# Four of 32 gathered columns per chunk fetched by one-hot matmuls instead of indirect DMA, and gelus a step ahead, in a graph and mixture-of-experts kernel

### What is the reference?

```python
def ffn(x, ...):                       # x [6250, 256], 4 experts, top 2
    h = (x @ W_gat).reshape(M, 4, 4)                   # 16 numbers a node
    src, dst = edge_index + self loops                 # 131072 edges
    e = leaky_relu(a_src[src] + a_dst[dst], 0.2)       # 4 heads
    ee = exp(e - segment_max(e, dst)[dst])
    alpha = ee / segment_sum(ee, dst)[dst]
    scores = layernorm(segment_sum(h[src] * alpha, dst) + b_gat).mean(heads)
    w = softmax(top_k(scores, 2))
    return sum(g[e] * (gelu(x @ W1[e] + b1[e]) @ W2[e] + b2[e]) for e in range(4))
```

### What does the change do?

In chunks 1 to 28 the last four columns, in chunks 29 to 31 the last eight, are no longer gathered by GpSimd. A table of all 49 x 128 node rows, split into three bf16 parts, is kept in SBUF. For a column, `lanes` holds each edge's source partition in every partition (stored once to DRAM and read back with a broadcast), VectorE compares it with the partition number (`chosen`, one-hot), TensorE multiplies it with the table in two halves of 500 and 480 columns, three products each summed in PSUM, and VectorE multiplies by the one-hot of the node tile (`of_tile`) and sums over the 49 tiles into `got`. The second layer's accumulator `po` shrinks from four banks to two, to make room for `pk`. VectorE handles chunk q and then the evictions of step q, where before it handled chunk q + 1 and then the evictions of step q. ScalarE does the gelus of step q + 1 in step q.

```diff
--- before.py
+++ after.py
@@ -30,6 +30,7 @@
 EXPERTS, HIDDEN = 4, 512
 FFN_BLOCK = 7
 Y_SLOTS = 3
+PICKED, PICKED_LATE = 4, 8
 V_ROW = 2 * (P + 1)
 KV_EARLY = 39
 GATHERED_EARLY = 2
@@ -88,6 +89,22 @@
             back(t - 1, i - 1 if s == 0 else i, 1 - s)
     in_pairs(eng, count, step)
     back(count - 1, (count - 1) // 2, (count - 1) % 2)
+
+
+def picked(g, c):
+
+    if g is GNN or c == 0:
+        return 0
+    return PICKED if c <= NT // FFN_BLOCK * EXPERTS else PICKED_LATE
+
+
+def picked_before(c):
+    return sum(picked(FFN, k) for k in range(c))
+
+
+def landed(g, c):
+
+    return 16 * sum(g.chunk - picked(g, k) for k in range(c % g.slots, c + 1, g.slots))
 
 
 def at(a, n):
@@ -1212,7 +1229,7 @@
                     pool.wait_ge(weighed, c - (SLOTS - 1))
                     if g is GNN:
                         pool.wait_ge(last_weighed, c - (SLOTS - 1))
-                for t in range(T):
+                for t in range(T - picked(g, c)):
                     column = c * T + t
                     pool.indirect_dma_start(
                         out=got[:, u, t, :], out_offset=None, in_=self.row_dram[g.name][:, :],
@@ -1229,7 +1246,7 @@
                 dve.memset(neg[:, W:W + T], 0.0).then_inc(neg_clear, 1)
 
             def logits_sum(dve, c, i, u):
-                dve.wait_ge(gathered[u], i * (16 * T) + 16 * T)
+                dve.wait_ge(gathered[u], landed(g, c))
                 dve.tensor_tensor(e[:, :, 1:T + 1], got[:, u, :, C:C + H].rearrange("p t h -> p h t"), ed[:, :, at(c * T, T)], ALU.add)
                 dve.tensor_copy(e[:, :, 0:1], m[:, (u - 1) % SLOTS, :, T:T + 1])
 
...
@@ -2044,12 +2061,30 @@
             b1, b2 = self.sb(here, "b1", [P, EXPERTS, FT]), self.sb(here, "b2", [P, EXPERTS, D])
             hid_even = self.sb(here, "hid", [P, FT, B * P])
             yrow = self.found[:, :].rearrange("p (t d) -> p t d", d=D)
-            ph, po = self.ps(here, "ph", [P, 4, 512]), self.ps(here, "po", [P, 4, 512])
+            ph, po, pk = self.ps(here, "ph", [P, 4, 512]), self.ps(here, "po", [P, 2, 512]), self.ps(here, "pk", [P, 2, 512])
             names = ("w_loaded", "hid_made", "hid_ready", "out_made", "out_used", "room_free")
             w_loaded, hid_made, hid_ready, out_made, out_used, room_free = (self.sem(here, n) for n in names)
+            R, T, MOST = FFN.row, FFN.chunk, max(PICKED, PICKED_LATE)
+            columns = picked_before(FFN.chunks)
+            halves = ((0, (NT + 1) // 2), ((NT + 1) // 2, NT))
+            place = self.sb(here, "place", [P, 2, columns])
+            turned = self.sb(here, "turned", [P, 2, P], BF16)
+            lanes = self.sb(here, "lanes", [P, MOST * P], BF16)
+            of_tile = self.sb(here, "of_tile", [P, MOST, NT])
+            lanes_dram = self.dram("picked_lanes", [columns, P], BF16)
+            names = ("place_ready", "place_turned", "turned_ready", "lanes_out", "chosen_ready", "pick_made", "pick_used")
+            place_ready, place_turned, turned_ready, lanes_out, chosen_ready, pick_made, pick_used = (self.sem(here, n) for n in names)
+            lanes_in = self.sem(here, "lanes_in")
             y_out = self.sem(here, "y_out")
-            edge = self.chunk_parts(FFN, here, fin, finm, self.gather_parts(FFN, here, here))
-            begun = self.starts_parts(FFN, here, po[:, 3, 0:P], po[:, 3, P:2 * P])
+            parts = self.gather_parts(FFN, here, here)
+            got = parts.got
+            edge = self.chunk_parts(FFN, here, fin, finm, parts)
+            begun = self.starts_parts(FFN, here, pk[:, 0, 0:P], pk[:, 0, P:2 * P])
+            place_i = begun.same[:, 0:2 * columns].bitcast(I32).rearrange("p (k c) -> p k c", k=2)
+            table = begun.room[:, FT * B * P:].bitcast(BF16)[:, 0:3 * NT * R].rearrange("p (n t r) -> p n t r", n=3, r=R)
+            masked = begun.same[:, 0:NT * R].rearrange("p (t r) -> p t r", r=R)
+            spare = begun.ramp[:, 0:NT * R].rearrange("p (t r) -> p t r", r=R)
+            chosen = begun.ramp.bitcast(BF16)[:, 0:2 * MOST * P].rearrange("p (s n) -> p s n", s=2)
             hid = (hid_even, begun.room[:, 0:FT * B * P].rearrange("p (f n) -> p f n", f=FT))
             by_tile = self.y_dram.rearrange("(t p) e d -> p t e d", p=P)
             block = here.enter_context(nc.Block())
@@ -2058,6 +2093,11 @@
 
                 for q in range(steps):
                     step(q % blocks, q // blocks, q, q % 2)
+
+            def of_pair(c, k):
+
+                n = picked(FFN, c)
+                return range(k * n // BANKS, (k + 1) * n // BANKS)
 
             @block.gpsimd
             def _(pool):
...
@@ -2075,14 +2115,31 @@
                         sp.dma_start(b1[:, e, f:f + 1], io["L0_ffn_b1"][e, f * P:(f + 1) * P].rearrange("(p a) -> p a", a=1)) \
                           .then_inc(w_loaded, 16)
 
-                edge.sp_store(sp, 0, 0)
+                for n, a in enumerate(range(0, columns, P)):
+                    b = min(a + P, columns)
+                    sp.wait_ge(turned_ready, n + 1)
+                    sp.dma_start(lanes_dram[a:b, :], turned[0:b - a, n, :]).then_inc(lanes_out, 16)
+                sp.wait_ge(lanes_out, 16 * ((columns + P - 1) // P))
+
+                def load_lanes(c):
+                    if c >= FFN.chunks:
+                        return
+                    if c > 1:
+                        sp.wait_ge(chosen_ready, c - 1)
+                    n = picked(FFN, c)
+                    sp.dma_start(lanes[:, 0:n * P],
+                                 lanes_dram[at(picked_before(c), n), :].rearrange("c p -> (c p)").partition_broadcast(P)) \
+                      .then_inc(lanes_in, 16)
+                load_lanes(1)
 
                 def step(b, e, q, s):
-                    edge.sp_store(sp, q + 1, 1 - s)
+                    load_lanes(q + 2)
+                    edge.sp_store(sp, q, s)
                     sp.wait_ge(out_used, q * BANKS + BANKS)
                     sp.dma_start(by_tile[:, at(b * B, B), e, :], yrow[:, :, :]).then_inc(y_out, 16)
                 walk(step)
-                for c in range(steps + 1, FFN.chunks):
+                for c in range(steps, FFN.chunks):
+                    load_lanes(c + 2)
                     edge.sp_store(sp, c, c % 2)
                 edge.sp_end(sp)
                 begun.sp_end(sp)
@@ -2090,7 +2147,25 @@
 
             @block.tensor
             def _(pe):
+                pe.wait_ge(place_ready, 1)
+                for n, a in enumerate(range(0, columns, P)):
+                    b = min(a + P, columns)
+                    mm = pe.transpose(pk[0:b - a, 1, n * P:(n + 1) * P], place[:, 0, a:b], self.ident[:, :])
+                mm.then_inc(place_turned, 1)
                 pe.wait_ge(w_loaded, 16 * EXPERTS * (3 + FT))
+
+                def pick(c, j):
+
+                    for a, (t0, t1) in enumerate(halves):
+                        h = (picked_before(c) + j) * 2 + a
+                        if a == 0 and j == 0:
+                            pe.wait_ge(chosen_ready, c)
+                        if h >= 2:
+                            pe.wait_ge(pick_used, h - 1)
+                        for n in range(3):
+                            mm = pe.matmul(pk[:, a, 0:(t1 - t0) * R], chosen[:, c % 2, j * P:(j + 1) * P],
+                                           table[:, n, t0:t1, :].rearrange("p t r -> p (t r)"), start=(n == 0), stop=(n == 2))
+                        mm.then_inc(pick_made, 1)
 
                 def first_layer(b, e, q, f, half):
                     if half == 0 and not (q == 0 and f < 2):
@@ -2103,9 +2178,10 @@
                         mm.then_inc(hid_made, 1)
 
                 def second_layer(e, q, s, t):
-                    bank, side = t // 2, t % 2 * D
-                    if side == 0 and q > 0:
-                        pe.wait_ge(out_used, (q - 1) * BANKS + (bank + 1))
+                    bank, side = t // 2 % 2, t % 2 * D
+                    pair = q * BANKS + t // 2
+                    if side == 0 and pair >= 2:
+                        pe.wait_ge(out_used, pair - 1)
                     for f in range(FT):
                         mm = pe.matmul(po[:, bank, side:side + D], hid[s][:, f, t * P:(t + 1) * P], w2[:, e, f, :],
                                        start=(f == 0), stop=(f == FT - 1))
@@ -2122,6 +2198,9 @@
                         second_layer(e, q, s, t)
                         if more and 1 <= t < 5:
                             first_layer(*ahead, q + 1, (t + 3) // 2, (t + 3) % 2)
+                        if t % 2 or t == B - 1:
+                            for j in of_pair(q + 1, t // 2):
+                                pick(q + 1, j)
                 for n in range(FT * 2):
                     if n == 4:
                         begun.pe_last(pe)
@@ -2129,9 +2208,16 @@
                         pe.wait_ge(begun.done, 1)
                     first_layer(0, 0, 0, n // 2, n % 2)
                 walk(step)
```

(103 more changed lines are left out.)

### What did one profiled run look like?

How to read it: one execution, slowest core, us unless ns; L and a number is a source line. 1 busy time by engine, 2 the same in 40 slices (tenths; PEclk the granted TensorE clock), 3 DMA queues, 4 the chain that set the end, 5 groups by cost and what they waited for, 6 DMA issues and landing times. The chain is left out here.

```text
span 3129.1 us, 19146 instructions
## 1 busy us (share of the span) xinstructions
PE 1313.0 (42%) x4490; PEld 883.1 (28%) x4490; DVE 1691.9 (54%) x2849; ACT 1207.3 (39%) x2380; POOL 2155.8 (69%) x2142
## 2 busy tenths in 40 slices
PE   2757611222222222221341566666666666661023
PEld 1523410111111111110330344444444444441012
DVE  7978899988888888884854111111111111111147
ACT  1522357766666676663430222222222222221012
POOL 0565657777777777776676777777777777777660
PEclk9878855555555555555555788888888888886557
DMA  4512646766666666665523122222222211122176
GB/s 130 189 54 74 194 135 227 235 209 209 217 212 216 220 211 210 211 218 189 165 61 100 30 42 42 42 42 42 42 42 42 42 37 37 36 42 47 17 255 247
DMA packets 223040, 392.05 MB, mean 125 GB/s; under 512 B 52803, under 2 KB 175346, under 8 KB 215504
## 3 DMA queue, kind: packets, MB, share of 16 engines
q1 hardware_dynamic: 132948, 258.07, 24.0%
q0 software_dynamic: 80880, 124.27, 16.9%
q10 hardware_dynamic: 9100, 8.50, 0.8%
HBM read 201.15 MB, written 189.55 MB: 125 GB/s over the span
## 5 line engine op out<-in xcount | busy, mean ns | idle before, releaser
L1217 POOL DMA_INDIRECT stage_got<-ffn_rows,setup_src_ffn x1024 | 985.0, 962 | 311.9 <-issue 311.9
L1217 POOL DMA_INDIRECT edges_got<-gnn_rows,edges_src_gnn x728 | 758.2, 1041 | 240.7 <-issue 221.5
L2099 PE MATMUL stage_ph<-ffn_xt_all,stage_w 128*128 128x448 f32 x896 | 408.1, 598 | 468.2 <-ACT stage_hid L2150 202.3
L1324 DVE TENSOR_TENSOR_SCAN stage_y<-stage_decays,stage_y 128x960 f32<-128x960 f32 (+2 forms) x256 | 521.1, 2090 | 5.1 <-issue 5.0
L1340 ACT ACTIVATE stage_rows<-stage_y 128x3640 f32<-128x3640 f32 (+1 forms) x88 | 399.9, 4544 | 0.0
L2099 PEld LDWEIGHTS stage_ph<-ffn_xt_all,stage_w 128*128 128x128 f32 x896 | 182.7, 208 | 615.2 <-ACT stage_start_parts L2150 203.8
L1233 DVE TENSOR_TENSOR stage_chunk_parts<-stage_got,edges_ffn_ed_edge 128x128 f32<-128x128 f32 x32 | 13.3, 416 | 592.3 <-DMA stage_got<-ffn_rows,setup_src_ffn 592.3
L1613 PE MATMUL stage_pm<-setup_ident,stage_mix_parts 128*128 128x128 f32 x98 | 33.4, 445 | 676.8 <-DVE stage_mix_parts L1686 604.2
L2176 DVE TENSOR_TENSOR search_found<-stage_po,stage_b 128x512 f32<-128x512 f32 x112 | 69.7, 625 | 420.9 <-PE stage_po L2110 416.1
L1282 ACT ACTIVATE stage_y<-stage_chunk_parts 128x56 f32<-128x56 f32 (+1 forms) x88 | 23.8, 271 | 670.4 <-DVE stage_chunk_parts L1254 669.9
L1300 DVE TENSOR_TENSOR stage_y<-edges_got,stage_y 128x896 f32<-128x896 f32 x168 | 262.9, 1671 | 0.3 <-ACT stage_y L1282 0.3
(11 more groups left out here) (465 smaller groups left out, 2588.7 us busy)
## 6 DMA issues: line engine op xcount, KB each, us to landing
state_gnn<-stage_rows SPq DMA_DIRECT2D x56, 1848.0 KB
y<-search_found SPq DMA_DIRECT2D x28, 896.0 KB, 4.2
tail_fin_y<-y SPq DMA_DIRECT2D x7, 3584.0 KB, 17.0
stage_got<-ffn_rows,setup_src_ffn POOLq DMA_INDIRECT x1024
edges_got<-gnn_rows,edges_src_gnn POOLq DMA_INDIRECT x784, 3.5
state_ffn<-stage_rows SPq DMA_DIRECT2D x32, 384.0 KB, 2.3
mix_rows<-stage_mix_parts SPq DMA_DIRECT2D x49, 131.0 KB, 2.1
x_again_mix<-mix_rows SPq DMA_DIRECT2D x7, 917.0 KB, 6.1
```

Of the source, the lines that this page charges most:

```text
L1217: pool.indirect_dma_start(out=got[:, u, t, :], out_offset=None, in_=self.row_dram[g.name][:, :], in_offset=bass.IndirectOffsetOnAxis(ap=sr ...
L1324: ins = dve.tensor_tensor_scan(some, r[s][:, 0:b - a, :].rearrange("p c t -> p (c t)"), some, 0.0, ALU.mult, ALU.add)
L2099: mm = pe.matmul(ph[:, f % 2 * 2 + half, 0:HALF], w1[:, e, k, f * P:(f + 1) * P], xt_all[:, k, at(b * (B * P) + half * HALF, HALF)], start ...
```

### How long did it take before?

| | us |
|---|---|
| median of 3 runs | 3130.18 (3125.85 to 3136.21) |
| profiled execution's own time | 3130.82 |
| its span in the trace | 3129.1 |
| POOL busy | 2155.8 (69%) |
| DVE busy | 1691.9 (54%) |
| PE busy | 1313.0 (42%) |
| ACT busy | 1207.3 (39%) |

### What did the forecast say?

The prediction took GpSimd's back-to-back gathers to bound the stage: 3130 us less 171 us for 136 dropped gathers plus 14 us for a longer start and slowed gathers gives 2973 us, range 2955 to 3035.

### Faster or slower?

New time over old: 0.9601, so faster.

The changed kernel takes 3006.56 us (median of 5 runs, 2998.78 to 3008.93), the kernel before 3130.85 us (3125.85 to 3136.21). The ratio is 0.9601, 95% interval 0.9587 to 0.9614: 124 us or 4.0% faster. The prediction, 2973 us with a range of 2955 to 3035, holds it; it expected 158 us of gain where 124 came.

The account below looks back on a forecast made before the run.

Parts of the forecast that it names:

- GpSimd is the limit, each gather is worth its 1.255 us: GpSimd's back-to-back gathers: dropping 136 of 1024 at 1.255 us each saves 171 us, all on the path.
- The new work is hidden behind GpSimd: One-hot work on TensorE and VectorE must fit chunks of 35.1 us, late ones of 30.1 us; claimed to just fit.
- serial loop of 31 to 34 us: Logits, exps, gelu, TensorE's tiles, picks, last column and choosing in series: 31 to 34 us, just fitting a chunk.
- The gelu a step ahead brings nothing by itself: ScalarE's gelu: the forecast sum gave it no gain; table load and gelu entered the serial loop at 4 us.
- A matmul of 500 columns at about half of 0.42 us: TensorE's 24 one-hot matmuls of 500 or 480 columns: at most 0.42 us each, 10 us together, half of it likelier.
- the prediction's upper bound: TensorE's one-hot matmul: at most 0.42 us, taken from a full-clock f32 piece of 448 columns.
- VectorE's sum over 980 elements at 1.1 us: VectorE, per one-hot column: sum about 1.1 us beside two products of 0.69 us, with drains some 2.7 us.
- the last three chunks, with eight columns each, just fit GpSimd's 30 us: VectorE in late chunks: eight columns at 22 us plus 7.5 us of old work just fit 30 us.
- 14 us off for a longer start and gathers slowed by the busier VectorE: Start of the stage and GpSimd's gathers: an estimated loss of 14 us, taken off the gain.
- The counter-scenario: VectorE and TensorE's loop sets the period, TensorE at low clock: 42 us a step, about 3165 us; slower given 0.04.

### Why was the prediction right in direction and range, and 34 us short?

What the change did: GpSimd's gathers, back to back at 1.255 us, set the pace of this stage, and it took 136 of 1024 away, worth 171 us. 124 us arrived. The traces of GpSimd and VectorE before and after show where the rest went. 13.9 us come from the lag of VectorE's last logits behind the last gather (15.4 us after, 1.5 before), 14.5 us are six stand-stills of GpSimd, 14.0 us are what gathers take beyond 944 ns (22.1 us after, 8.1 before), and 2.1 us lie behind the last logits, where the rest of the kernel takes 175.0 us instead of 172.9. From 170.7 us this leaves 126.2; the spans of the two profiled executions differ by 125.4, the medians by 124.3.

- **GpSimd is the limit, each gather is worth its 1.255 us: right.** VectorE still waits for landings in 27 of 32 chunks. With the gathers left out and nothing in their place the kernel took 2979.3 us against 3126.2: 147 of the 166 us that its 132 gathers are worth.
- **The new work is hidden behind GpSimd: right up to chunk 28.** With all gathers kept and the one-hot fetch done in addition the kernel took 3131.6 us against 3126.2, so 136 columns of matmuls and sums cost 5.5 us when there is room. The prediction's serial loop of 31 to 34 us for four columns did fit below 35.1: where VectorE is late at the start of the stage and waits for no landing, the loop takes 31 us. With six columns and a cheaper sum it took 35.3 us a step and GpSimd, needing 32.6, waited for it; the time was 2979.2 us.
- **The gelu a step ahead brings nothing by itself: as the prediction's sum had it.** Alone it gave 3126.2 against 3127.4 us.
- **A matmul of 500 columns at about half of 0.42 us: right.** Six of them take 1.40 us at the high clock, 0.23 us each. In the last chunks, where TensorE has little else to do and waits 0.9 us or more before each column, they take 2.63 us at the low clock, 0.44 us each and so above the prediction's upper bound; VectorE still never waits for them there.
- **VectorE's sum over 980 elements at 1.1 us: wrong, 2.15 us.** It was given without a row for such a sum. A column then costs VectorE 3.56 us instead of 2.7, eight of them 28.5 instead of 22, and the prediction's step that the last three chunks, with eight columns each, just fit GpSimd's 30 us fails: they take 35.2 us. With the products written so that the sum reads neighbouring elements it took 1.17 us, the lag at the end fell from 15.4 to 4.7 us, and the kernel took 2980.2 us. With four instead of eight columns in the last three chunks the time was 3000.3 us against 3126.2, the same 0.960 as with eight: the last twelve one-hot columns of the change bring nothing. The Trainium skill, page "SBUF — State Buffer", section "Door 1: The DMA port swizzle", says that SBUF is read at full bandwidth while accesses fall into the same line of 16 bytes and pays for each new line; the trace agrees in direction, with 2153 ns where the elements lie 80 bytes apart and 1174 ns where they are neighbours; no run varied the distance, so the 16 bytes themselves are not shown.
- **14 us off for a longer start and gathers slowed by the busier VectorE: too little, and mostly for another reason.** The start cost next to nothing, since the first gather comes at 1658.2 against 1657.9 us and a late first step is caught up by chunk 5. GpSimd lost 14.5 us standing still and 14.0 us in longer gathers, 28.5 us in all. The one-hot work is the smaller part of it: leaving the gathers out, with no one-hot work at all, already gave six stand-stills with 9.9 us and 5.7 us of longer gathers (13.8 against 8.1). Loading the lanes once instead of every chunk took 4.4 us off the stand-stills and 4.4 us off the longer gathers (2994.4 us against 3127.4). The stand-stills come with chunks of 28 gathers, whatever replaces the other four. The prediction had no term for them.
- **The counter-scenario, a TensorE at the low clock that stretches the loop to 42 us: did not come.** The clock rose with the work: over 1860 to 2600 us the granted clock is 0.82 of full speed before, 0.92 with four columns and 1.00 with six, while TensorE is busy 483, 646 and 680 of these 740 us.

So the main cause of the outcome is the number of gathers on the engine that sets the pace, 136 x 1.255 = 171 us. The shortfall of 47 us is 14 us of VectorE falling behind in the last three chunks (11 of them its strided sum), 28.5 us of slower going on GpSimd, 2 us behind the stage, and some 2 us that are not placed. The prediction allowed 14 us for all of it, so its number held only because its range reached up to 3035. Why GpSimd stands still is open.

### What carries over to other kernels?

Where one engine issues a fixed-cost operation back to back, count the operations: each one taken away is worth at most its period, until the next loop is as long (here 124 of 171 us arrived, and the point lies between five and six columns a chunk). A reduction over a strided view has to be priced by its stride, not by its element count; writing the product in the order in which it is summed took 1.0 us per column out of the sum and put 0.6 us back into the two products (1.82 instead of 1.24 us), and with a fifth column it made the fastest kernel measured, 2938.0 us or ratio 0.9392. And give the tail of a pipeline no more of the replaced work than its slowest engine can do in the shorter period.

### What did the runs show of the hardware that was not expected?

- With 28 gathers a chunk GpSimd stands still 1.9 to 3.2 us after the first gather of every fourth chunk from chunk 7 on, 112 gathers apart, in all six kernels of that form, among them the one without one-hot work, the one with the lanes loaded once, and the one with the wait written twice. With 32 or 27 gathers a chunk there is no stand-still over 0.5 us in the stage at all, and with 26 only those in which GpSimd waits for VectorE. The distance would suit a cycle of 16 gathers that meets the start of a chunk (16 and 28 meet every 112). The kernel with the gathers left out speaks against it: its second chunk has 32 gathers instead of 28, which would move the meeting, counted from the start of the stage, to chunks 8, 12 and so on, but its stand-stills come in chunks 7, 11, 15, 19, 23 and 27 like the others'. The cause is open.
- Getting rid of it pays: in the kernel whose sum reads neighbouring elements, a fifth column a chunk was worth 0.0142 or 44 us, where its 28 gathers account for 35 us; the 11.2 us of stand-stills are gone with it.
- Pairs of gathers of 1.2 and 1.45 us instead of 0.94 come while VectorE weighs and scans a chunk. Of the 33 gathers over 1.15 us in the changed kernel 31 overlap that scan, which reads two operands in SBUF. Before the change there are five over 1.15 us, and that place mostly shows 1.07. With five columns and the strided sum they come in 29 of 32 chunks, 22.3 us in all. Their number differs from kernel to kernel (18 with the gathers only left out, 24 with the lanes loaded once, 11 with all gathers kept); no run took them away, and that the scan slows them is not shown.
